# Adding the last-stage results onto y in the output by accumulating transfers, instead of reloading y and adding on GpSimd

**Profile.** One profiled execution on the slowest core, in us unless ns is written; L12 is line 12 of the kernel. 1 busy time (PEld: TensorE's weight loads), 2 busy tenths in 40 slices (PEclk: granted clock), 3 DMA queues, 4 the chain that ended last, 5 costly groups with the idle time before them and its releaser, 6 DMA issues.

```text
span 832.3 us, 11714 instructions; the slowest of 8 cores (819.3 to 832.3 us)
## 1 busy us (share of the span) xinstructions
PE 696.7 (84%) x4555; PEld 657.1 (79%) x4555; DVE 652.0 (78%) x823; ACT 383.0 (46%) x520; POOL 418.2 (50%) x151
## 2 busy tenths in 40 slices
PE   1767888878697789999999899989999998997730
PEld 0656777767577689999999899989999997997620
DVE  6899999999999684756556667676767565999998
ACT  2233434343443555565555357545755524853430
POOL 2846765564775553645444444444444410355654
PEclk9989998898999999999999999999999998999975
DMA  8534323241424344546461824283426108276633
GB/s 239 162 117 127 109 81 112 78 127 64 126 87 167 127 146 171 186 148 198 166 204 50 283 108 160 115 271 130 156 109 221 65 1 273 106 254 236 220 145 126
DMA packets 72502, 124.25 MB, mean 149 GB/s; under 512 B 2736, under 2 KB 63296, under 8 KB 69376
## 3 DMA queue, kind: packets, MB, share of 16 engines
q1 hardware_dynamic: 72448, 123.51, 43.8%
HBM read 97.26 MB, written 26.23 MB: 148 GB/s over the span
## 4 chain that ended last, share of the span: by engine, by line
PE 57%; DVE 33%; DMA 5%; issue 3%; POOL 1%; ACT 0%; DVEq 0%; SPq 0%; POOLq 0%
PE psum L1371 38%; DVE pairs L900 9%; PE psum L1280 9%; DVE tile_max L630 9%; DVE row_lo L614 4%; PE psum L1285 4%; DMA load_ring<-in_x_keys 3%; DVE result L906 2%; PE psum L1424 2%; PE psum L1311 1%; DVE load_ring L703 1%; PE psum L1257 1%; DMA early_rows<-in_x_rows 1%; PE psum L1265 1%; DMA sig_all<-sig_scratch 1%
## 5 line engine op out<-in xcount | busy, mean ns | idle before, releaser
L973 POOL TENSOR_TENSOR key_lo<-load_ring,key_hi 128x1024 fp32r<-128x1024 f32 (+1 forms) x57 | 109.3, 1936 | 185.1 <-ACT key_hi L1084 185.1
L1371 PE MATMUL psum<-vq_hi,key_hi 128*128 128x258 f32 x380 | 108.4, 285 | 1.1 <-ACT key_maxT L1048 1.1
L1371 PE MATMUL psum<-vq_hi,key_lo 128*128 128x258 f32 x380 | 107.9, 284 | 0.0
L1371 PE MATMUL psum<-vq_lo,key_hi 128*128 128x258 f32 x380 | 107.8, 284 | 0.0
L1371 PE MATMUL psum<-o_hi,g_hi 128*128 128x320 f32 x320 | 103.4, 323 | 0.0
L762 DVE RECIPROCAL attn_inv<-psum 128x2 f32<-128x2 f32 x100 | 17.1, 171 | 109.4 <-PE psum L1371 109.3
L1371 PE MATMUL psum<-o_lo,g_hi 128*128 128x320 f32 x320 | 100.0, 313 | 0.0
L1371 PE MATMUL psum<-o_hi,g_lo 128*128 128x320 f32 x320 | 99.7, 312 | 0.0
L979 POOL TENSOR_TENSOR o_lo<-out,o_hi 128x1280 fp32r<-128x1280 f32 x20 | 76.7, 3834 | 27.8 <-ACT o_hi L1092 27.8
L766 DVE SCALAR_TENSOR_TENSOR out<-psum,attn_inv,out 128x256 f32<-128x256 f32 x200 | 87.6, 480 | 3.7 <-DVE attn_inv L762 0.2
L1371 PE MATMUL psum<-fused_split,p_hi 128*128 128x320 f32 x320 | 73.9, 320 | 11.8 <-ACT comp L1217 11.8
(11 more groups left out here) (185 smaller groups left out, 2010.3 us busy)
## 6 DMA issues: line engine op xcount, KB each, us to landing
out<-in_x_pos SPq DMA_DIRECT2D x20, 1280.0 KB, 6.9
load_ring<-in_x_keys SPq DMA_DIRECT2D x20, 1280.0 KB, 6.9
load_ring<-in_x_rows SPq DMA_DIRECT2D x10, 1280.0 KB, 7.4
y_scratch<-y_out SPq DMA_DIRECT2D x20, 640.0 KB, 3.0
out<-result SPq DMA_DIRECT2D x19, 640.0 KB, 3.4
load_ring<-y_scratch SPq DMA_DIRECT2D x6, 1280.0 KB, 7.4
late_rows<-in_x_rows SPq DMA_DIRECT2D x5, 1280.0 KB, 7.2
early_rows<-in_x_rows SPq DMA_DIRECT2D x4, 1280.0 KB, 7.2
```

The source lines that it names most:

```text
L973: pool.tensor_tensor(piece_of(by_place(key_lo_of(s)), n), piece_of(slot4(s % 2), n), piece_of(by_place(key_hi_of(s)), n).bitcast(F32), ALU ...
L1371: last = pe.matmul(dst, a, x, start=(n == 0), stop=(n == 3 * len(pairs_) - 1))
```

**Old kernel.**

| what | us |
|---|---|
| time of the kernel (median of 3) | 835.46 |
| span of the profiled core, the slowest (cores: 819.3 to 832.3) | 832.3 |
| stretch 740 to 800 us (60 us): VectorE busy | 59.0 |
| the same: TensorE busy | 45.8 |
| the same: GpSimd busy | 34.1 |
| the same: ScalarE busy | 22.5 |
| one `pairs` operation (L900), mean of 40 | 2.055 |
| one `result` operation (L906), mean of 40 | 0.823 |
| one add on GpSimd (L996), load_ring slots, mean of 11 | 3.176 |
| one relu on ScalarE (L1217), mean of 76 | 0.619 |

**Task.**

```python
def layer0(x, conv_w, conv_b, gamma):        # x: (4, 256, 160, 160), float32
    v = x.reshape(B, C, N)
    vq  = einsum('bcn,bdn->bcd', v, softmax(v, axis=2))
    out = gamma * einsum('bcn,bcd->bnd', softmax(v, axis=1), vq).reshape(B, C, H, W) + x
    return einsum('bchw,oc->bohw', out, conv_w) + conv_b       # this is y

def layer1(y, ...):
    ll, lh, hl, hh = haar_dwt(y)             # halves the resolution
    fused = relu(bn(conv1x1(concat(ll, lh, hl, hh), fusion_w)))
    spatial_out = sigmoid(conv7x7([mean, max] of fused)) * fused
    channel_out = sigmoid(mlp(mean) + mlp(max)) * spatial_out
    projected = relu(bn(conv1x1(channel_out, proj_w, proj_b))) # 256 -> 1024 channels
    a, b, c, d = haar_idwt(projected)        # sums and differences of the four quarters
    return interleave(a, b, c, d) + y
```

**Change tried.** The halves of y are now stored into the output tensor itself instead of the scratch tensor. In the last stage nothing is reloaded and no engine adds: GpSimd waits until y's store has landed and `result` is ready, and issues from its own queue one transfer for each half that adds `result` (SBUF) onto the output (HBM). The `result` ring has five buffers instead of three; the two extra y buffers are gone. The split of the last half is gone too. VectorE's work of the butterflies is unchanged.

```diff
-RESULTS = 3
-Y_SLOTS = 4
+RESULTS = 5
@@ sync: store_y
-                    sp.dma_start(y_dram[s // 2][:, t * POS:(t + 1) * POS], y_out[t][:]).then_inc(y_stored[t], 16)
+                    sp.dma_start(out[s // 2][:, t * POS:(t + 1) * POS], y_out[t][:]).then_inc(y_stored[t], 16)
@@ sync: end
-            def load_y(u):
-                for t in range(CT):
-                    sp.wait_ge(y_stored[t], 16 * (u + 1))
-                sp.dma_start(y_slot(u), y_dram[u]).then_inc(y_loaded[u % Y_SLOTS], 16)
-            sp.wait_ge(keys_ready, S * PIECES)
-            load_y(0)
-            load_y(1)
-            for t in range(CT):
-                sp.wait_ge(attn_done[t], S * JC)
-            for u in range(2, Y_SLOTS):
-                load_y(u)
             store_y(LAST_OWN)
-            for u in range(OWN):
-                for t in range(CT):
-                    sp.wait_ge(added[t], u + 1)
...
-                        sp.dma_start(out[u][:, ...], result_rows(u, t)[:, first:end]).then_inc(out_stored[u % RESULTS], 16)
-                if u + Y_SLOTS < OWN:
-                    load_y(u + Y_SLOTS)
@@ vector: end
-            dve.wait_ge(y_loaded[LAST_U % Y_SLOTS], 16 * fills(LAST_U, Y_SLOTS))
-            dve.wait_ge(haar_done[CT - 1], OWN)
-            r = result_rows(LAST_U, CT - 1)[:, LAST_SHARE:JC]
-            dve.tensor_tensor(r, y_rows(LAST_U)[:, CT - 1, LAST_SHARE:JC], r, ALU.add).then_inc(last_added, 1)
@@ gpsimd: end
             for u in range(OWN):
-                pool.wait_ge(y_loaded[u % Y_SLOTS], 16 * fills(u, Y_SLOTS))
                 for t in range(CT):
+                    pool.wait_ge(y_stored[t], 16 * (u + 1))
                     pool.wait_ge(haar_done[t], u + 1)
-                    share = LAST_SHARE if u == LAST_U and t == CT - 1 else JC
-                    r = result_rows(u, t)[:, 0:share]
-                    pool.tensor_tensor(r, y_rows(u)[:, t, 0:share], r, ALU.add).then_inc(added[t], 1)
+                    pool.dma_start(out[u][:, t * POS:(t + 1) * POS], result_of(u, t),
+                                   accum_op=ALU.add).then_inc(out_stored[u % RESULTS], 16)
```

More of the change, by code:

```diff
@@ L84, in build @@
           map_scales, identity, out):
-    y_dram = nc.dram_tensor("y_scratch", [OWN, P, CT * POS], F32).ap()
     sig_dram = nc.dram_tensor("sig_scratch", [H2, W2], F32).ap()
@@ L195, in build @@
             result = [result_even, result_odd] + [sb(f"result{k}", [P, CT, 4, PX], F32, area) for k in range(2, RESULTS)]
-            more_y = [sb(f"more_y{k}", [P, TILES, C], F32, area) for k in range(Y_SLOTS - 2)]
         psum = ctx.enter_context(nc.psum_tensor("psum", [P, 8, 512], F32))
@@ L223, in build @@
         pos_loaded = sems("pos_loaded", 2)
-        y_loaded = sems("y_loaded", Y_SLOTS)
         sig_loaded = sems("sig_loaded", GATES - 1)
@@ L315, in build @@
         haar_done = sems("haar_done", CT)
-        added = sems("added", CT)
-        last_added = sem("last_added")
         block = ctx.enter_context(nc.Block())
@@ L325, in slot4 @@
             return slot(k).rearrange("p (t r) c -> p t r c", t=CT)
[L328 to L333, removed]
         def key_hi_of(s):
@@ L431, in build, with result_of @@
         LATE_OWN = own_of(STAGE2_PIECES).start
[L433 to L438, removed]
+        def result_of(u, t):
+            return result[u % RESULTS][:, t].rearrange("p a n -> p (a n)")
         @block.sync
@@ L524, in _ @@
                     load_sig(GATE_AT[s])
-            def load_y(u):
-                for t in range(CT):
-                    sp.wait_ge(y_stored[t], 16 * (u + 1))
-                sp.dma_start(y_slot(u), y_dram[u]).then_inc(y_loaded[u % Y_SLOTS], 16)
-            sp.wait_ge(keys_ready, S * PIECES)
-            load_y(0)
-            load_y(1)
-            for t in range(CT):
-                sp.wait_ge(attn_done[t], S * JC)
-            for u in range(2, Y_SLOTS):
-                load_y(u)
-            store_y(LAST_OWN)
-            for u in range(OWN):
-                for t in range(CT):
-                    sp.wait_ge(added[t], u + 1)
[L547 to L552, removed]
-                if u + Y_SLOTS < OWN:
-                    load_y(u + Y_SLOTS)
+            store_y(LAST_OWN)
             for k in range(RESULTS):
-                sp.wait_ge(out_stored[k], 16 * (CT * len(range(k, OWN, RESULTS)) + (k == LAST_U % RESULTS)))
+                sp.wait_ge(out_stored[k], 16 * CT * len(range(k, OWN, RESULTS)))
         @block.vector
```

**Estimate beforehand.** TensorE bounds the last stage, ending at 780.5 us; relu and butterfly reach 784, the last transfer adds 5 to 7: span 789 to 791, kernel 793. A few microseconds for slow transfers make 796 us likeliest, range 788 to 828.

**Effect.** Faster: a run takes 3.2% less time than it did.

The kernel takes 809.77 us (median of 4 runs, 808.0 to 812.02) against 835.43 us before (median of 4 runs). The ratio is 0.9684, 95% interval 0.9647 to 0.9721: 25.7 us less. The range 788 to 828 us holds it; the likeliest value, 796 us, was 13.8 us too low. Some executions of the experiments ran at a lower granted clock on some cores and took longer (the 842.25 us of the first experiment is one); the ratios leave them out.

The account below looks back on a forecast made before the run.

Parts of the forecast that it names:

- The main cause of the gain: Last stage: without GpSimd's adds VectorE needs 20 x 3.14 = 63 us and would be done near 778 us.
- The new bound on the engines: Last stage: TensorE becomes the bound; its 480 matmuls from 710.1 us need about 70 us, ending at 780.5 us.
- The step that was mis-sized: End of last stage: last accumulating transfer 5 to 7 us, between a 3.4 us store and that plus half a load.
- a few microseconds: Last stage: added for transfers slower than the 3.5 us step of the halves that fill part of the ring of five.
- 3.2 us were reckoned: From span to whole kernel: a span of 789 to 791 us was taken to give 793 us for the kernel.
- side calculation: Last stage: at 4.5 us for each accumulating transfer the stage ends near 809 us and the kernel takes 812 us.
- Its rival: Last stage: twenty non-overlapping transfers, 7.1 us each from 718.5 us, end at 860 us; kernel about 863 us; slower overall 0.14.

Follow-up runs that it names:

- the first experiment: The kernel before with GpSimd's twenty adds of y and VectorE's closing add left out, reloads kept: 815.77 us (812.32 to 842.25), ratio 0.9569.

**Why the prediction was right, and where it was off.**

**The main cause of the gain.** The kernel became 25.7 us faster because GpSimd's adds of y, which had held VectorE up, are gone: two `pairs` operations took 4.12 us beside a 3.21 us add and 1.56 us without. The prediction put the whole gain on VectorE freed of them and counted nothing for the missing reloads. With the adds alone left out and the 13 MB of reloads kept, the last stage (from the gate's reciprocal to the end of the span) went from 125.1 to 80.4 us: right. The changed kernel keeps 24.5 us of that, with a stage of 100.6 us. The Trainium skill, "SBUF — State Buffer", section "Who interferes with whom", says that a VectorE instruction with two SBUF inputs contends with a GpSimd instruction that reads SBUF. The traces agree for `pairs`, and show that the GpSimd transfers that took the adds' place leave it at 1.56 us.

**The new bound on the engines.** The prediction put TensorE at 3.5 us for each half and its end at 780.5 us. Measured: a step of 3.52 us at full granted clock and TensorE's end at 782.5 us on a core whose gate came 0.7 us later. The last result, forecast for 784 us, stood at 786.5. Right within 2.5 us.

**The step that was mis-sized: the accumulating transfers.** The prediction put 5 to 7 us behind the last result for the last transfer and then "a few microseconds" for transfers slower than the 3.5 us step, about 9 us in all. It priced one transfer from issue to landing, and not how long twenty in a row keep the DMA engines busy. They landed 4.1 to 4.3 us apart, so twenty of them needed 88 us from the first issue, and 22.0 us stood behind the last result. That is 13 of the 13.8 us by which 796 us was too low. The last result came 2.5 us later than forecast, and the median time is only 1.3 us above the profiled span where 3.2 us were reckoned; these two nearly cancel. The prediction's side calculation, 4.5 us each giving 812 us, describes what came about, but its 4.5 us was taken from no measurement, so that it lies so near is luck. Its rival, transfers that don't overlap at 7.1 us each, did not occur: the DMA engines ran without a gap.

**What makes a transfer 4.2 us.** A packet of 5,120 bytes takes 0.20 us as a plain store and 0.53 us on average when it accumulates into the output. Each DMA engine has eight in a transfer: 8 x 0.53 = 4.2 us, above the 3.52 us step of the halves; 20 x 8 x 0.53 = 85 us. With the same transfers as plain stores from the same queue the stage took 82.0 us against 100.6, so the accumulation and not GpSimd's queue gives back 18.6 us of the 43 to 45 that were won (15.6 us if the changed kernel with three result buffers, run on the same chip, is the comparison). With the sum kept in SBUF instead of the output the packets took 0.416 us and the stage 83.7 us (one run). So both parts are shown: the accumulation doubles a packet, and what the output in HBM adds pushes the transfer past the step.

**What HBM's part is, and what stays open.** The traces point to the neighbouring core (0 and 1, 2 and 3, ...), which adds onto HBM at the same time. In each pair one core has the longer span, by 5.1 to 10.7 us over the four pairs of the changed kernel and the four of the same kernel with three result buffers. In all eight, that core's last 5.5 to 12.0 us hold no packet over 0.45 us, while on the other core such packets go on until the last 1.0 to 2.3 us. With the two cores of a pair set side by side from the start of their spans, the longer one's packets take 0.53 to 0.55 us on average while both add, and 0.404 us after the neighbour's last one. On core 5 more than two transfers are left by then (308 packets of 128 to a transfer), so its own queue has not run out; its rate rises from 148 GB/s in 780 to 790 us to 181 in 790 to 800. This is not settled. The clocks of two cores are not aligned, no run switched a neighbour off, and one run fits it less well: with only every second half accumulated, the packets past the first 48 of a transfer took 0.404 to 0.412 us even when, by the same setting side by side, the neighbour's transfer was under way. Those overlaps are short, though, up to 3.0 us.

The Trainium skill, "HBM Reference", section "Specifications (TRN2)", says that two cores share a domain's bandwidth, about 358 GB/s each. The 148 to 156 GB/s of landed data between 770 and 790 us, read and written again, would be 296 to 312 GB/s of HBM traffic (an estimate: twice the window's figure), below that share, and the 181 of the next window would be 362; no run here shows the limit itself.

**The ring of five** carries no part of the gain. With three buffers and the same accumulating transfers the stage took 97.6 us (on another chip) against 100.6, VectorE waiting 3.0 us for a buffer on the way.

**What to carry to other kernels.**

When an add on GpSimd runs beside VectorE operations with two SBUF inputs, price it by what it adds to VectorE (2.56 us here), not by its own 3.2 us off the critical path. Handing such an add to an accumulating transfer moves it off both engines, but count the transfer at twice the packet time of a plain store, and at 2.6 times (0.53 against 0.20 us) where all cores add into HBM at once, multiply by the number of transfers, and compare that with the stage it must hide behind: above it, the difference piles up behind the last result, and it did so with three result buffers as with five. If the transfers come out only a fifth too slow, as here, giving a few of the adds back to an engine is the next thing to try; it wasn't tried in these runs, and each add on GpSimd beside a `pairs` would cost VectorE its 2.56 us again.

**What the runs showed of the hardware.**

- An accumulating transfer of float32 (5,120 bytes per partition and packet) takes 0.416 us a packet on average from SBUF to SBUF. Into HBM the median is 0.404 us, which is also the mean of the packets after the neighbouring core's last one. A plain store takes 0.20 us.
- Into HBM, with all eight cores doing it, three packets in ten took longer than 0.41 us, up to 2.4 us on core 5 and 3.0 on core 0, mean 0.52 to 0.54 us. Of plain stores from the same queue fewer than one packet in a hundred took over 0.30 us (mean 0.20 us).
- A lone accumulating transfer of 640 KB into HBM, issued every 7.0 us, landed in 6.2 us: its first sixteen packets took 1.0 to 1.1 us each on seven cores and 1.8 on the eighth, its last eighty 0.40 to 0.42.
- Issuing an accumulating transfer kept GpSimd busy for 0.86 us, a plain one of the same shape 0.53 us. Neither slowed VectorE's operations of two SBUF inputs, which stayed at 1.56 us for two.
- The page's HBM read total leaves out what an accumulating transfer reads of its destination: 84.16 MB, with or without the accumulation.
